# Third column block of a banded convolution on 64-row matmul pairs

### What is the reference?

```python
def _gn(v, G=4, eps=1e-5):
    g = v.reshape(B_, G, C_ // G, H_, W_)
    m = jnp.mean(g, axis=(2, 3, 4), keepdims=True)
    s = jnp.var(g, axis=(2, 3, 4), keepdims=True)
    return ((g - m) / jnp.sqrt(s + eps)).reshape(v.shape)
# layer 0: 13x13, one filter per channel, 'reflect' padding of 6
x = x + _L0_conv_ref(_gn(x), L0_conv_w)
# layer 1: 3x3, 8 channels to 8, signs of the weights times their mean size, 'edge' padding
x = x + _L1_conv_ref(_gn(x), L1_conv_weight, L1_conv_bias)
```

### Which lines change?

The third column block is no longer computed by full-height matmuls on stacked `hi` and `lo`. Of each step's eight block rows, the first four are computed by matmuls on partitions 0 to 63 straight from `hi` and `lo`, into the first bank; the last four by matmuls on partitions 64 to 127, into the second bank, from copies of the lower 64 partitions that hold only those four rows. There are six such matmuls, three pairs, for four before. The copies have 1040 bytes per partition in place of 2080. In even steps the twelve full-height matmuls come first, in odd steps the six half-height ones.

```diff
-        side = [sides[:, r * PX:(r + 1) * PX] for r in range(RING)]
+        PS = 4 * J_IN
+        side_hi = [sides[:, 2 * r * PS:(2 * r + 1) * PS] for r in range(RING)]
+        side_lo = [sides[:, (2 * r + 1) * PS:(2 * r + 2) * PS] for r in range(RING)]
...
-                sp.dma_start(side[r][0:P_HALF], hi[r][0:P_HALF]).then_inc(side_ready[r], 16)
+                sp.dma_start(side_hi[r][P_HALF:P], hi[r][0:P_HALF, PS:]).then_inc(side_ready[r], 16)
                 sp.wait_ge(lo_ready, m + 1)
-                sp.dma_start(side[r][P_HALF:P], lo[r][0:P_HALF]).then_inc(side_ready[r], 16)
+                sp.dma_start(side_lo[r][P_HALF:P], lo[r][0:P_HALF, PS:]).then_inc(side_ready[r], 16)
...
+            def full_blocks(m, starts, stops):
+
+                n, part = divmod(m, PARTS)
+                k, r = n // TILES, m % RING
+                for wt, srcs in ((whi, (hi, lo)), (wlo, (hi,))):
+                    for j in range(2):
+                        for src in srcs:
+                            for a in (0, 4):
+                                w = part * BLK_W + j * P
+                                mm = nc.tensor.matmul(sums(part)[:, a:a + 4, :], wt[k % 2][:, w:w + P],
+                                                      part_rows(src[r])[:, a:a + 4, j:j + J_OUT],
+                                                      start=starts and j == 0 and wt is whi and src is hi,
+                                                      stop=stops and wt is wlo and j == 1)
+                return mm
+
+            def half_blocks(m, starts, stops):
+
+                n, part = divmod(m, PARTS)
+                k, r = n // TILES, m % RING
+                w = part * BLK_W + 2 * P
+                top, low = slice(0, P_HALF), slice(P_HALF, P)
+                pe.wait_ge(side_ready[r], 32 * (m // RING + 1))
+                for i, (wt, top_src, low_src) in enumerate(((whi, hi, side_hi), (whi, lo, side_lo),
+                                                            (wlo, hi, side_hi))):
+                    flags = dict(start=starts and i == 0, stop=stops and i == 2)
+                    nc.tensor.matmul(sums(part)[:, 0:4, :], wt[k % 2][top, w:w + P],
+                                     part_rows(top_src[r])[top, 0:4, 2:2 + J_OUT], **flags)
+                    mm = nc.tensor.matmul(sums(part)[:, 4:8, :], wt[k % 2][low, w:w + P],
+                                          part_rows(low_src[r])[low, :, 2:2 + J_OUT], **flags)
+                return mm
...
-                pe.wait_ge(side_ready[r], 32 * (m // RING + 1))
-                for wt in (whi, wlo):
-                    for a in (0, 4):
-                        w = part * BLK_W + 2 * P
-                        mm = nc.tensor.matmul(sums(part)[:, a:a + 4, :], wt[k % 2][:, w:w + P],
-                                              part_rows(side[r])[:, a:a + 4, 2:2 + J_OUT],
-                                              start=False, stop=wt is wlo)
+                if m % 2 == 0:
+                    full_blocks(m, True, False)
+                    mm = half_blocks(m, False, True)
+                else:
+                    half_blocks(m, True, False)
+                    mm = full_blocks(m, False, True)
                 mm.then_inc(part_done, 1)
```

More of the change, by code:

```diff
@@ L404, in _ @@
                 pe.wait_ge(lo_ready, m + 1)
-                for wt, srcs in ((whi, (hi, lo)), (wlo, (hi,))):
-                    for j in range(2):
-                        for src in srcs:
-                            for a in (0, 4):
[L409 to L412, removed]
-                pe.wait_ge(side_ready[r], 32 * (m // RING + 1))
-                for wt in (whi, wlo):
-                    for a in (0, 4):
-                        w = part * BLK_W + 2 * P
-                        mm = nc.tensor.matmul(sums(part)[:, a:a + 4, :], wt[k % 2][:, w:w + P],
-                                              part_rows(side[r])[:, a:a + 4, 2:2 + J_OUT],
-                                              start=False, stop=wt is wlo)
+                if m % 2 == 0:
[4 more added lines that the diff above has]
+                    mm = full_blocks(m, False, True)
                 mm.then_inc(part_done, 1)
```

### What does the profiler show before the change?

How to read it: one execution, slowest core, us unless ns; L and a number is a source line. 1 busy time by engine, 2 the same in 40 slices (tenths; PEclk the granted TensorE clock), 3 DMA queues, 4 the chain that set the end, 5 groups by cost and what they waited for, 6 DMA issues and landing times.

```text
span 645.8 us, 7633 instructions; the slowest of 8 cores (635.7 to 645.8 us)
## 1 busy us (share of the span) xinstructions
PE 545.1 (84%) x2722; PEld 253.9 (39%) x2722; DVE 532.0 (82%) x583; ACT 410.4 (64%) x453; POOL 153.5 (24%) x69
## 2 busy tenths in 40 slices
PE   0019989899988999898999999699879788888995
PEld 0004434344433444343444444245434344444443
DVE  3779999899999799999899863678758677776893
ACT  0036677488676596775877784577666666766670
POOL 1036443534435344253634420000000000000000
PEclk9999999899999999999999999699999999999998
DMA  8976999989999989978677768999999999999986
GB/s 232 313 228 164 301 292 283 292 226 290 279 274 273 269 226 287 275 216 212 156 190 195 199 175 215 262 243 328 301 318 311 328 310 312 324 320 323 335 314 207
DMA packets 113131, 171.09 MB, mean 265 GB/s; under 512 B 7373, under 2 KB 73805, under 8 KB 113093
## 3 DMA queue, kind: packets, MB, share of 16 engines
q1 hardware_dynamic: 104160, 137.04, 77.7%
q10 hardware_dynamic: 8933, 33.56, 13.6%
HBM read 77.90 MB, written 67.11 MB: 225 GB/s over the span
## 4 chain that ended last, share of the span: by engine, by line
PE 37%; DMA 26%; DVE 22%; SPq 5%; issue 5%; ACT 3%; DVEq 0%; ACTq 0%
PE acc L410 25%; DMA x<-y 21%; PE acc L418 8%; DVE halves L735 7%; DVE xbn L656 4%; DMA x<-in_xb 3%; DVE yst L748 3%; SPq L290 3%; PE acc L455 2%; SPq L251 2%; ACT halves L569 2%; DMA y<-yst 2%; DVE yst L824 2%; ACT x L574 1%; DVE weights L720 1%
## 5 line engine op out<-in xcount | busy, mean ns | idle before, releaser
L410 PE MATMUL acc<-halves,weights 128*128 128x512 f16 x1152 | 271.4, 386 | 14.9 <-DVE yst L748 7.7
L455 PE MATMUL acc<-x,sign 128*128 128x512 f16 x584 | 177.5, 386 | 27.3 <-ACT x L595 22.5
L410 PEld LDWEIGHTS acc<-halves,weights 128*128 128x128 f16 x1152 | 112.7, 99 | 157.2 <-DVE yst L748 14.7
L807 DVE TENSOR_TENSOR x<-halves,x 128x2048 f16<-128x2048 f32 (+2 forms) x39 | 84.1, 2157 | 51.8 <-ACT x L574 48.0
L735 DVE SCALAR_TENSOR_TENSOR halves<-x,gain,halves 128x1040 f16<-128x1040 f32 x64 | 112.2, 1754 | 16.6 <-ACT halves L499 16.5
L363 POOL TENSOR_TENSOR mixed<-x 128x1040 f32<-128x1040 f32 x32 | 68.0, 2124 | 192.3 <-DVE halves L735 182.5
L569 ACT ACTIVATE halves<-x,shift_n,gain_y 128x2048 f32<-128x2048 f32 (+1 forms) x35 | 72.4, 2068 | 58.2 <-DMA x<-y 58.1
L516 ACT ACTIVATE square_buf<-yst,unlevel 128x1024 f16<-128x1024 f32 x64 | 72.8, 1138 | 49.8 <-DVE yst L748 49.8
L418 PE MATMUL acc<-sides,weights 128*128 128x512 f16 x384 | 98.8, 380 | 1.0 <-DMA sides<-halves 0.9
L656 DVE BATCH_NORM_STATS2 xbn<-x 128x6 f32<-128x508 f32 (+1 forms) x128 | 80.0, 666 | 16.2 <-DMA x<-in_xb 15.8
L363 POOL TENSOR_TENSOR x<-x 128x1040 f32<-128x1040 f32 x32 | 85.1, 2661 | 28.7 <-DVE mv L666 26.0
(11 more groups left out here) (81 smaller groups left out, 339.3 us busy)
## 6 DMA issues: line engine op xcount, KB each, us to landing
x<-y SPq DMA_DIRECT2D x73, 512.0 KB, 23.8
y<-yst SPq DMA_DIRECT2D x32, 1024.0 KB, 6.5
x<-in_xb SPq DMA_DIRECT2D x56, 520.0 KB, 6.7
sides<-halves SPq DMA_DIRECT2D x192, 130.0 KB, 4.4
y<-yst ACTq DMA_DIRECT2D x26, 896.0 KB, 12.0
y<-mixed ACTq DMA_DIRECT2D x9, 896.0 KB, 11.7
x<-in_xb SPq DMA_DIRECT2D x8, 585.0 KB, 7.1
bandf<-in_band SPq DMA_DIRECT2D x8, 384.0 KB, 6.0
```

Of the source, the lines that this page charges most:

```text
L410: nc.tensor.matmul(sums(part)[:, a:a + 4, :], wt[k % 2][:, w:w + P], part_rows(src[r])[:, a:a + 4, j:j + J_OUT], start=(j == 0 and wt is w ...
L455: mm = nc.tensor.matmul(out, wt, src[:, c0 + tap - 1:c1 + tap - 1, 1:1 + J_OUT], start=first, stop=last)
L807: nc.vector.tensor_tensor(dst[:, ws, 1, cs, 1:1 + J_OUT], src, dst[:, ws, 0, cs, 1:1 + J_OUT], ALU.subtract).then_inc(ready, 1)
```

### How fast was the old version?

| | |
|---|---|
| median of 3 runs | 645.06 us (644.25 to 695.2) |
| the profiled execution's own time | 647.56 us |
| its span on the slowest core | 645.8 us |
| PE busy | 545.1 us (84%) |
| DVE busy | 532.0 us (82%) |
| ACT busy | 410.4 us (64%) |
| POOL busy | 153.5 us (24%) |
| copies into `sides` | 192 of 130.0 KB, 4.4 us from issue to landing |

### What happened to the run time?

New time over old: 0.9964, so close to no change.

| | before | after |
|---|---|---|
| median | 645.33 us (16 runs) | 642.62 us (16 runs, 641.62 to 644.72) |
| ratio after to before | | 0.9964, 95% interval 0.9951 to 0.9977 |
| span of the profiled execution | 645.8 us | 640.9 us |

The change makes the kernel 0.36% faster by the ratio, 2.3 us of 645.33 us (2.7 us by the medians). The medians above include every run, the ratio leaves disturbed ones out.

What follows compares the result with a forecast made beforehand. TensorE and VectorE were taken to share the bound in the first layer; net 0.12 us per step over 61 steps gave 7.3 us, about 5 us after VectorE's share, so 640 us was predicted, between 633 and 651.

Steps and rivals of the forecast that it cites:

- Six 64-row matmuls in pairs cost three slots: First layer, side matmuls on TensorE: each pair runs at once on both array halves, 0.65 us, saving 0.22 us per step.
- A change of height costs 0.1 us, once per step: First layer, TensorE switching between full and half height: 0.1 us, once per step on average, leaving net 0.12 us per step.
- The 213 us of PE on the chain are 61 steps that all gain, less something for VectorE: TensorE's chain share: 61 steps give 7.3 us; VectorE, 96% busy until 340 us, takes some back, leaving about 5 us.
- The gain is capped at VectorE's 12 us of idle time plus 5 us: Even with a free switch, the gain is at most VectorE's 12 us of idle time plus 5 us in the last group.
- The halved copies count nothing: Side copies: halving frees DMA time, but PE waited only 3.3 us for the copies, so nothing was counted.
- The odd steps' order costs nothing: First layer, odd steps: copies are needed 2.6 us earlier; nothing was counted for the copies.
- The pairs might not overlap, 666 us: Rival, first layer: six slots cost 1.30 us, 96 steps 375 us instead of 356, ending near 666 us; slower had chance 0.10.

### Why was the prediction wrong on the size?

The kernel takes 642.62 us where 640 us was forecast; faster was right, but the gain of 2.3 us (by the ratio to before) is under half of the 5 us.

The main cause: until the statistics of the last channel group are taken VectorE sets the pace, so a shorter TensorE step brings nothing there. These first two thirds of layer 0 took 235.9 us on five of the eight cores before the change and 235.9 us on five of them after it. Only the last third, 31 steps in which VectorE has no more statistics to take, got shorter, from 108.8 to 105.9 us. 31 steps at 0.11 us would be 3.4 us, and 2.9 of them came out.

- *Six 64-row matmuls in pairs cost three slots.* Right. The two of a pair start within 0.02 us of each other, and pairs follow each other in 0.22 us. The Trainium skill says in "TensorE: Matmul & The Clock Gate", Part 3 (packing small matmuls), that matmuls in distinct row groups run at once, their starts some 4 ns apart; this trace agrees, with starts 0 to 18 ns apart and 3 ns in the middle.
- *A change of height costs 0.1 us, once per step.* Right: 0.31 us from the last matmul of one kind to the first of the other, against a slot of 0.217, in both directions. The step of TensorE went from 3.475 to 3.365 us, 0.11 saved where 0.12 was forecast. With the full height first in every step, so two changes per step, a step took 3.47 us and the last third of layer 0 109.3 us, no less than before (109.4). The Trainium skill, "TensorEngine Tiling (Array Packing)", Key Properties, says that changing the tiling mode drains TensorE; the 0.10 us agree with that.
- *The 213 us of PE on the chain are 61 steps that all gain, less something for VectorE.* This is the step that failed: in place of 61 steps only the 31 of the last third gained. The chain names one path where two are of nearly the same length, and shortening it lets the other take over. After the change the matmuls' share went from 213 to 192 us, and the time fell by only 2.3 us. Two experiments show it. In the kernel before with one side matmul left out per step 20.8 us of TensorE's work are gone, twice what the change saves; the first two thirds stayed at 236.8 us (mean of the cores, 236.7 before), and 2.7 us were gained in all. In the kernel before with 30 us of statistics taken off VectorE and all of TensorE's work kept, the first two thirds fell from 236.7 to 222.7 us. With the statistics left out in both kernels the same change was worth 8.9 us (634.12 to 625.23), 5.6 us of them in the stretch where it had been worth nothing; there TensorE also waited less for the halved copies (2.7 us in place of 8.6 on the slowest core), so the 5.6 us are not the shorter step alone.
- *The gain is capped at VectorE's 12 us of idle time plus 5 us.* Not exceeded, but useless as a cap. Of the idle time 8.0 us (on the slowest core between 60 and 340 us) were waits for ScalarE, mostly one at each turn of a channel group, where ScalarE had itself waited 2.6 us for a matmul. A TensorE step that is 0.11 us shorter made such a wait 0.13 us shorter, from 1.37 to 1.24 us, and left the rest.
- *The halved copies count nothing.* Right for this kernel: the kernel before with half the bytes copied took 644.8 us, 0.9989 of before (0.9965 to 1.0013), though the DMA engines' share fell with the change from 0.93 to 0.82 between 140 and 240 us.
- *The odd steps' order costs nothing.* Not contradicted: the kernel before with that order alone took 645.36 us, 1.0014 of before, in an interval that holds 1, although TensorE waited 2.9 to 11.0 us per core for the copies in the first two thirds, before 0 to 2.2 us.
- *The pairs might not overlap, 666 us.* They do overlap. (The 19 us between 375 and 356 us, added to 645, would give 664 us.)

The kernel with one side matmul left out should have gained some 31 x 0.217 = 6.7 us in the last third and gained 3.4. Its trace accounts for most of the difference. At the turn of a channel, about 350 us, TensorE now waited 2.6 to 2.9 us for VectorE, where before it waited 0.5 us on most cores. And on seven of its eight cores TensorE ran 3.4 us of that third at half clock; these took 106.0 to 106.4 us, the eighth took 104.3 us, 4.5 less than the usual 108.8.

### What carries over to other kernels?

A share of the chain of waits is not what a saving on it is worth. Before counting it, look in each stage at whether the nearly full engine waits for the one that is made faster, and follow such a wait on when it names a third engine. Here VectorE's waits named no matmul until 340 us; those for ScalarE went back to one, and even so a shorter matmul step took only 0.13 us off each. That leaves the 31 steps without statistics, 3.4 us, of which 2.9 showed in layer 0 and 2.3 in the time. Pairs of half-height matmuls pay only when the changes of height are fewer than the slots that they save: at 0.10 us a change and 0.217 us a slot, grouping them over two steps left 0.11 us a step.

### What did the runs show of the hardware?

- Taking work from TensorE where it then waits went with more time at half clock (1.2 of 2.4 GHz). In the first 340 us a core spent on average 5.5 us there before, 11.9 us after the change, 12.4 us with one side matmul left out, and 0.4 us in the kernel with fewer statistics whose TensorE was busy nearly without a break.
- What such a spell cost depended on where it fell. Before the change each core had one or two spells of 3.4 us at the turns of a channel group near 115 and 205 us, where TensorE waits 2.7 us for VectorE. The five cores with one took 235.9 us to the mark that ends the first two thirds, the three with two took 238.0 us: a spell there made VectorE's wait at that turn 3.04 us in place of 1.37. One core of the kernel with half the bytes copied had none and took 233.8 us. After the change the five cores with one spell at a turn again took 235.9 us, though they had one to three more near 74, 173 or 265 us; one core with a spell at both turns took 238.0 us, and the two whose spells at both turns were 6.8 us long took 240.2 and 240.3 us, and there VectorE also waited 2.3 us for matmuls.
- The clock took back only about 0.3 us of the gain: the usual core before (344.7 us from the first to the last sum of rows) and the usual one after (341.8 us) differ by 2.9 us, the means of the eight cores (346.1 and 343.4 us) by some 2.65 us.
- The six weight loads of 64 rows cost nothing beside the four of 128: two loads of 0.09 us each go with every pair, and pairs still follow in 0.22 us.
